# Row maxima made 17 tiles ahead instead of 15, in all three attentions

**Profile.** The page is one execution under the profiler, slowest core; times in us unless marked ns, Lnnn a source line. Parts: engine busy times, 40 slices in busy tenths (PEclk is TensorE's granted clock), DMA queues, the critical chain, the costliest instruction groups (busy, mean ns, idle before and its releaser), DMA issues.

```text
span 1359.7 us, 24469 instructions
## 1 busy us (share of the span) xinstructions
PE 1233.1 (91%) x7856; PEld 818.1 (60%) x7856; DVE 883.2 (65%) x2093; ACT 657.5 (48%) x1132; POOL 364.3 (27%) x525
## 2 busy tenths in 40 slices
PE   6899989999998988788788988999999898989987
PEld 3577767777776866534343444888888544444434
DVE  4768777785777689586868683233333687877733
ACT  3366646665664646134343446544543244444442
POOL 2144424434442645022222222000000022222210
PEclk9799999999999989689898998999999699999999
DMA  4000000000000004512121200000002221313001
GB/s 125 1 1 2 1 0 0 0 0 0 0 0 3 14 12 106 140 51 51 39 61 37 63 1 1 1 1 0 0 0 56 46 67 36 83 29 97 10 1 31
DMA packets 51979, 39.69 MB, mean 29 GB/s; under 512 B 13220, under 2 KB 49488, under 8 KB 51920
## 3 DMA queue, kind: packets, MB, share of 16 engines
q1 hardware_dynamic: 51136, 38.66, 10.9%
q0 software_dynamic: 784, 0.28, 0.2%
HBM read 28.78 MB, written 9.44 MB: 28 GB/s over the span
## 4 chain that ended last, share of the span: by engine, by line
PE 70%; DVE 14%; issue 8%; SPq 2%; DMA 2%; ACT 2%; DVEq 1%; POOL 0%; POOLq 0%; ACTq 0%
PE values L846 9%; PE scores L808 8%; PE values L832 8%; PE values L1107 7%; PE work L772 7%; PE work L780 7%; PE scores L804 5%; DVE MX L1539 3%; PE work L781 3%; PE scores L811 2%; PE work L1119 2%; PE work L1121 2%; PE work L1120 2%; PE work L948 2%; PE scores L809 1%
## 5 line engine op out<-in xcount | busy, mean ns | idle before, releaser
L1539 DVE TENSOR_REDUCE MX<-work 128x1 f32<-128x512 f32 (+2 forms) x576 | 269.3, 504 | 109.3 <-PE work L781 106.0
L1287 ACT ACTIVATE PS<-scores 128x512 f32<-128x512 f32 x320 | 185.6, 599 | 224.8 <-PE scores L804 224.2
L704 POOL TENSOR_TENSOR PL<-full,PH 128x512 fp32r<-128x512 f32 x160 | 207.2, 1295 | 308.9 <-ACT PH L1263 308.3
L715 POOL TENSOR_SCALAR_AFFINE_SELECT PS<-PS 128x256 f32<-128x256 f32 (+1 forms) x320 | 118.4, 374 | 432.5 <-ACT PS L1287 432.0
L846 PE MATMUL values<-PS,VS 128*32 128x512 f32 (+3 forms) x1024 | 182.4, 462 | 1.6 <-POOL PS L715 1.4
L1262 ACT ACTIVATE full<-scores 128x512 f32<-128x512 f32 x160 | 95.6, 597 | 152.8 <-PE scores L811 150.9
L780 PE MATMUL work<-KS,QS 72*128 72x512 bf16 (+3 forms) x512 | 146.2, 327 | 22.3 <-DVE MX L1539 12.2
L781 PE MATMUL work<-maskb,identb 128*128 128x128 bf16 x768 | 162.9, 236 | 0.0
L804 PE MATMUL scores<-QS,KS 108*128 108x512 bf16 (+3 forms) x512 | 129.3, 317 | 6.1 <-ACT VS L1268 4.3
L1850 DVE SCALAR_TENSOR_TENSOR latent<-values,ge,latent 128x128 f32<-128x128 f32 x128 | 36.1, 344 | 132.6 <-PE values L1107 132.6
L1585 DVE RECIPROCAL sums<-sums 128x128 f32<-128x128 f32 x128 | 120.8, 944 | 0.0
(11 more groups left out here) (186 smaller groups left out, 2408.8 us busy)
## 6 DMA issues: line engine op xcount, KB each, us to landing
QS<-q_pieces SPq DMA_DIRECT2D x96, 96.0 KB
KS<-k_pieces SPq DMA_DIRECT2D x96, 96.0 KB
k_pieces<-piece SPq DMA_DIRECT2D x40, 128.0 KB, 2.4
q_pieces<-piece SPq DMA_DIRECT2D x24, 128.0 KB, 2.4
W<-in_w SPq DMA_DIRECT2D x1, 2048.0 KB
out<-X SPq DMA_DIRECT2D x4, 256.0 KB, 2.3
X<-in_x SPq DMA_DIRECT2D x1, 768.0 KB, 7.9
small<-in_w_small SPq DMA_DIRECT2D x1, 640.0 KB, 5.7
```

Of the source, the lines that this page charges most:

```text
L704: nc.gpsimd.tensor_tensor(PL[:, n % P_RING, :], full[:, n % FULL_RING, :], PH[:, n % P_RING, :].bitcast(F32), ALU.subtract).then_inc(s.low ...
L715: nc.gpsimd.affine_select(blocks, blocks, [[0, blocks.shape[1]], [1, P]], ALU.is_ge, nought, base=0, channel_multiplier=-1).then_inc(s.cau ...
L1287: nc.scalar.activation(PS[:, n % PS_RING, :], st[n % ST_BANKS][:, :], ACT.Exp, scale=HD_S ** -0.5).then_inc(s.probs.sem, 1)
L1539: last = v.tensor_reduce(MX[:, g % 2, i, h % GROUP:h % GROUP + 1], src[:, c:c + w], AX_X, ALU.max, negate=True)
```

**Timings so far.**

| what | before |
|---|---|
| median of 3 runs | 1361.11 us (1353.29 to 1361.58) |
| profiled execution, its own time | 1362.44 us |
| span of its profile | 1359.7 us |
| TensorE matmul busy | 1233.1 us (91%) |
| VectorE busy | 883.2 us (65%) |
| ScalarE busy | 657.5 us (48%) |
| GpSimd busy | 364.3 us (27%) |
| chain that ended last | PE 70%, DVE 14%, issue 8% |

**Computes.**

```python
scores = jnp.einsum('bqhd,bkhd->bhqk', q, k) / math.sqrt(hd)
scores = jnp.where(causal, scores, jnp.asarray(-1000000000.0, scores.dtype))
probs = jax.nn.softmax(scores, axis=-1)
attn = jnp.einsum('bhqk,bkhd->bqhd', probs, v).reshape(Bb, Tt, d) @ Wproj
x = x + attn
```

**Patch.** The maxima run 17 tiles ahead. Their split is at tile 3 of a group in place of 5 and their turn at tile 5 in place of 7; the transposes of the outputs go from tile 5 to tile 7. The order of the names, and with it the PSUM bank of each, follows. Each attention's first batch has 17 maxima ahead of its loop and its last batch has none in the last 17 tiles. The final transpose no longer waits for a copy out of its own bank separately.

```diff
-AHEAD = 15
+AHEAD = 17
+SPLIT_AT, TURN_AT = 3, 5
...
 def turn_step(g):
 
-    return pv_step(group_calls(g) - 1) + 3
+    return pv_step(group_calls(g) - 1) + 5
...
-        if n < ST_TILES and n % GROUP_TILES == GROUP_TILES - 3:
+        if n < ST_TILES and n % GROUP_TILES == TURN_AT:
...
-            def copied(s, b, names):
+            def copied(s, b, names, then=None):
 
                 for k in range(WORK_BANKS):
                     there = [name for name in names if s.work.bank(name) == k]
-                    if there:
+                    if there and (then is None or s.work.bank(then) != k):
                         s.work.wait_copied(pe, b, there[-1])
...
-                copied(s, b, [f"y{g}" for g in range(GROUPS)])
+                copied(s, b, [f"y{g}" for g in range(GROUPS)], "yT")
                 s.work.wait_free(pe, b, "yT")
...
-                        if g < GROUPS and n % GROUP_TILES == GROUP_TILES - 5:
+                        if g < GROUPS and n % GROUP_TILES == SPLIT_AT:
                             split_maxima(s, b, step, g, "max")
-                        if g < GROUPS and n % GROUP_TILES == GROUP_TILES - 3:
+                        if g < GROUPS and n % GROUP_TILES == TURN_AT:
                             turned(s, b, f"turn{g}", g)
-                        if following is not None and n == ST_TILES - 5:
+                        if following is not None and n == ST_TILES - GROUP_TILES + SPLIT_AT:
                             split_maxima(s, b, step, 0, "next_max")
-                        if following is not None and n == ST_TILES - 3:
+                        if following is not None and n == ST_TILES - GROUP_TILES + TURN_AT:
                             turned(s, b, "next_turn", 0)
```

More of the change, by code:

```diff
@@ L883, in attention @@
                         g = n // GROUP_TILES + 1
-                        if n % GROUP_TILES == GROUP_TILES - 3:
+                        if n % GROUP_TILES == TURN_AT:
                             if g < GROUPS:
```

**Effect.** The kernel now needs 1.1% more time.

The changed kernel takes 1373.45 us in the median of 6 runs (1371.01 to 1376.88), the kernel before 1359.05 us in 6 runs beside it (1353.29 to 1361.58). The ratio is 1.0109, 95% interval 1.0087 to 1.0131. Spans of the profiled executions: 1373.3 us against 1359.7.

A forecast was written before the change was run, and what follows sets the result against it. The prediction took TensorE to bound the attentions, with the change acting where it waits for VectorE. It summed 8 us, plus 3 from VectorE-bound waits, less 3 for transfers, to 8 us gained: 1353 us, range 1342 to 1363.

The forecast's parts named there:

- the longer lead buys nothing: Attentions: scores waiting for their turned maxima hardly lose time now, so maxima 17 tiles ahead bring no other gain.
- The waits of the turn for the outputs' scaling: Two attentions with heads of 8, turn at tile 7: 16.9 us in 20 waits on a shared PSUM bank go, partly regained.
- short waits: The other 17 waits of the turn, outside the VectorE-bound ones: some 8 us, to go nearly whole.
- long ones: Second attention's looped batches, 2.70 us each: most of 8 to 9 us return as maxima's waits for `MX`, 3 us gained.
- The transfers of the next batch's keys: Next batch's maxima start at tile 23 instead of 25: 1 us of new waiting in each of three batches, 3 us lost.
- The two extra tiles ahead of each loop: Ahead of each loop: 3.2 reductions of about 0.45 us cost 1.4 us; each last batch gives about that back.
- The strongest way to slower: Transfers land later, six looped batches wait 3 us each, VectorE-bound waits only move: 1368 us.

The follow-up runs named there:

- the first four experiments: Outputs' move alone, split and turn put back, lead of 17 alone, first queries read back before keys written: 1351.63, 1358.73, 1359.23, 1364.41 us; kernel before beside them 1358.49.

**Why the prediction was wrong.**

The prediction was 1353 us; the kernel took 1373.45 us, ratio 1.0109 to before.

- **The main cause.** The maxima are split at tile 3 and turned at tile 5 of a group, two tiles sooner. With those two put back to tiles 5 and 7 and all else as changed, the kernel takes 1358.73 us (ratio 1.0007): the early split costs 14.7 us by the medians, 13.9 by the ratios. The prediction had no term for it. It said that scores that wait for their turned maxima hardly lose time, so that the longer lead buys nothing, which was right, but what the earlier split would cost it left at nothing without a reason. An instruction put earlier into VectorE's order goes ahead of what stood there. At tile 3 the split stands right behind the next batch's layer norm; TensorE stands 2.70 us at the turn, and its projections, from which the next batch's keys are made, begin 17.0 us after the batch's start instead of 15.0. At tile 15 the copy of the turned maxima (1.23 us) goes before the last piece of these keys. Their writing to DRAM begins 35.1 us after the batch's start instead of 31.8 with the split put back (32.0 in the kernel before), and the maxima at tile 23 wait for them. Late in the first group of tiles alone, the split gives a ratio of 1.0066 and the writing begins at 32.8 us; late in the second group alone, 1.0080 and 33.9 us. So the keys' delay comes for about two thirds from the first place; how the lost time divides can't be told closer from intervals that overlap. The split's place also sets which PSUM bank each name gets, and no run has that alone.
- **The waits of the turn for the outputs' scaling, 16.9 us, go in part: right, but the gain was put too high.** With the outputs' transpose moved alone the kernel takes 1351.63 us, by its ratio 7.3 us less than before, where the prediction had 8 us from short waits and 3 from long ones. The three long ones went from 2.70 to 1.81 us each, 2.7 us back, close to the 3. Of the 8 us, 3.35 were one wait in the last batch, of which 2.60 us stayed as a wait for VectorE; the short ones were 5.5 us, and they went whole. New waits of the turn for the split, 2.7 us, took part of the gain.
- **The transfers of the next batch's keys: the way was right, the size was not.** The prediction allowed 1 us in each of three batches for maxima that start at tile 23 instead of 25. They wait 1.82, 1.85 and 3.43 us in the second attention and 1.45 us in the third, 8.6 us in all. The lead of 17 on top of the outputs' move, with the split late, costs 7.1 us (1358.73 against 1351.63), of which 3.5 us are seen as waits for keys inside the loops; with the first group's queries read back before the keys are written, the changed kernel takes 1364.41 us, 9.0 us less. The mistake was to hold the landing of the keys fixed, while the same change moved VectorE's work that comes before them.
- **The two extra tiles ahead of each loop: the size right, the return not.** 1.4 us were reckoned, 1.3 us measured in the third attention. About as much was to come back in each last batch: the last batch of the first attention takes 129.7 us instead of 133.1, that of the second 60.6 instead of 60.1.
- **The sum.** Outputs' move, 7.3 us gained; lead on top, 7.1 us lost; early split on top, 14.7 us lost: 14.5 us lost. As each step goes from one kernel to the next, this had to come out near the 14.4 us between the medians; it divides the loss and doesn't test it. Against the 8 us of gain that were forecast, 14.7 us are the split, 3.7 the outputs' move, and 4.1 the lead, for which 3 were allowed.
- **The strongest way to slower** named late transfers and 1368 us; its own terms, six waits of 3 us against 8 us gained, give about 1371. The place was right in the second attention, but the cause given was the earlier start of the maxima alone; with the lead of 17 alone the ratio is 1.0017 (0.9995 to 1.0039).

**What to carry to other kernels.**

When an instruction is moved earlier in an engine's order, price both sides: what stands before it at the new place (it waits for that), and what it now stands before (that comes later, and so does every transfer behind it). Then follow the engine that waits for it: here TensorE's stand at the turn delayed the keys more than the copy that went ahead of them did. Slack at the consumer is no reason to move a producer forward; with the turn back at tile 7 the loss was gone, and the only part shown to be worth keeping was the move of the outputs' transpose, 7.3 us. If two waits stand one behind the other between the same two points, undoing the first can lengthen the second, as it did here (waits of 1.8 to 3.4 us for the keys became 3.3 to 3.5); undo both, and then each.

**What was unexpected in the hardware.**

A longer single wait can cost more than its length, through TensorE's clock. Busy time by stretches, from the wait for `KS` at tile 23 to the end of the second batch of the second attention (stretch, its length, then busy us and instructions of PE, PEld (TensorE's weight loads), DVE, ACT, POOL, then the granted clock, DMA share, GB/s). In the changed kernel, after a wait of 1.85 us:

```profile
687.00:713.20 26.20, 24.52 (x185) 13.23 (x186) 16.84 (x40) 11.42 (x20) 5.85 (x16) 1.00 0.23 61
```

With the split late in the first group alone, after a wait of 3.34 us, the whole stretch and its first 6 us:

```profile
682.00:711.00 29.00, 27.36 (x185) 14.09 (x186) 16.87 (x40) 11.42 (x20) 5.85 (x16) 0.89 0.20 55
682.00:688.00 6.00, 5.80 (x23) 2.49 (x24) 3.00 (x9) 1.40 (x3) 0.70 (x2) 0.50 0.30 69
```

The same 185 matmuls take 27.36 us at a granted clock of 0.89 in place of 24.52 us at 1.00: right after the 3.34 us wait TensorE runs at 1.2 GHz instead of 2.4. That is why removing the turn's wait at tile 5 and meeting a longer one at tile 23 left that batch at 71.7 us, against 71.2. The traces of all the kernels go the same way: of the 21 waits for `KS` inside the loops, the twelve shorter ones are followed by such stretches at 1.00 (24.5 to 24.9 us busy), the nine longer ones, 3.46 us the longest, by stretches at 0.94 or 0.89 (26.1 to 27.4 us). No run changed the wait alone.

The clock also takes time where hardly any wait is added. The second batch of the third attention, before and then after the change:

```profile
1140.20:1199.50 59.30, 53.06 (x382) 25.91 (x380) 46.09 (x111) 27.72 (x48) 15.83 (x41) 1.00 0.22 57
```

```profile
1150.70:1214.00 63.30, 56.98 (x382) 27.59 (x380) 46.65 (x111) 27.64 (x48) 16.71 (x41) 0.92 0.21 54
```

TensorE's listed waits come to 6.1 us before and 6.2 after, but the same 382 matmuls take 3.9 us more, and the batch 4.0 us. Over the two profiled spans the mean granted clock is nearly the same (0.954 and 0.955); over all executions it is 0.959 before (mean of the 31 beside the first four experiments) and 0.956 after (mean of 6). How much of the whole loss is the clock's is not shown.
